# A fused transformer layer on eight cores: order of the first loads, of the late loads and of the Wd conversion

**Profiler page.** How to read it: one execution, slowest core, us unless ns; L and a number is a source line. 1 busy time by engine, 2 the same in 40 slices (tenths; PEclk the granted TensorE clock), 3 DMA queues, 4 the chain that set the end, 5 groups by cost and what they waited for, 6 DMA issues and landing times.

```text
span 1811.7 us, 25053 instructions; the slowest of 8 cores (1782.3 to 1811.7 us)
## 1 busy us (share of the span) xinstructions
PE 1720.1 (95%) x9840; PEld 884.1 (49%) x9840; DVE 810.7 (45%) x1035; ACT 417.0 (23%) x577; POOL 87.4 (5%) x110
## 2 busy tenths in 40 slices
PE   1899999999999999998798999999999999999999
PEld 1454555555555555554344545444554445444444
DVE  3645555555555555565547342224313442224323
ACT  1443444434333343343203110000110011000000
POOL 0000000000000000000140000000000000000000
PEclk9999999999999999999899999999999999999999
DMA  7724111130113111225475344245434544335413
GB/s 184 219 63 85 24 24 24 24 71 15 22 21 62 24 24 24 49 46 117 140 151 117 71 75 88 51 84 101 91 71 93 116 85 81 59 73 102 91 41 122
DMA packets 25801, 137.09 MB, mean 76 GB/s; under 512 B 3408, under 2 KB 3408, under 8 KB 14928
## 3 DMA queue, kind: packets, MB, share of 16 engines
q0 software_dynamic: 14688, 103.82, 30.7%
q1 hardware_dynamic: 10992, 31.60, 5.0%
HBM read 231.87 MB, written 7.34 MB: 132 GB/s over the span
## 4 chain that ended last, share of the span: by engine, by line
PE 89%; DMA 4%; DVE 3%; issue 3%; ACT 1%; DVEq 0%; POOLq 0%; ACTq 0%; SPq 0%
PE PS L877 28%; PE PS L759 28%; PE PS L890 15%; PE PS L801 4%; PE PS L835 4%; PE PS L818 4%; PE PS L852 3%; DMA AR<-x 3%; DMA AR<-wvp 1%; DVE SM L484 1%; PE PS L718 1%; PE PS L776 1%; ACT AR L664 0%; DMA AR<-wgp 0%; PE PS L803 0%
## 5 line engine op out<-in xcount | busy, mean ns | idle before, releaser
L759 PE MATMUL PS<-AR 128*128 128x512 bf16 (+1 forms) x2560 | 578.5, 375 | 0.0
L877 PE MATMUL PS<-AR 128*128 128x448 bf16 x2816 | 536.5, 353 | 12.6 <-DVE AR L562 11.8
L877 PEld LDWEIGHTS PS<-AR 128*128 128x128 bf16 x2816 | 275.4, 98 | 272.5 <-issue 17.8
L759 PEld LDWEIGHTS PS<-AR 128*128 128x128 bf16 x2560 | 242.3, 98 | 247.8 <-issue 5.1
L890 PE MATMUL PS<-AR 128*128 128x512 bf16 x1232 | 266.6, 379 | 1.3 <-DVE AR L562 1.3
L664 ACT ACTIVATE AR<-PS,SM 128x2048 bf16<-128x2048 f32 (+6 forms) x112 | 184.5, 1648 | 326.5 <-DVE SM L484 326.4
L484 DVE TENSOR_REDUCE SM<-PS 128x1 f32<-128x2048 f32 (+6 forms) x112 | 211.6, 1889 | 91.2 <-PE PS L803 87.6
L709 ACT ACTIVATE AR<-PS,SGP 128x448 f32<-128x448 f32 x88 | 55.8, 635 | 679.0 <-PE PS L877 679.0
L512 DVE COPY AR<-PS 128x1024 bf16<-128x1024 bf16 x224 | 132.0, 589 | 160.2 <-PE PS L818 159.6
L890 PEld LDWEIGHTS PS<-AR 128*128 128x128 bf16 x1232 | 120.5, 98 | 146.6 <-issue 1.7
L573 DVE TENSOR_TENSOR AR<-AR,PS 128x512 f32<-128x512 f32 x112 | 77.0, 688 | 222.8 <-PE PS L890 222.8
(11 more groups left out here) (44 smaller groups left out, 630.6 us busy)
## 6 DMA issues: line engine op xcount, KB each, us to landing
AR<-wgp POOLq DMA_DIRECT2D x22, 1024.0 KB, 7.5
AR<-wup POOLq DMA_DIRECT2D x22, 1024.0 KB, 7.8
AR<-x SPq DMA_DIRECT2D x16, 1024.0 KB, 6.8
AR<-wdp POOLq DMA_DIRECT2D x8, 1536.0 KB, 9.9
AR<-wdp POOLq DMA_DIRECT2D x8, 1280.0 KB, 8.8
AR<-wvp POOLq DMA_DIRECT2D x4, 2048.0 KB, 13.4
AR<-wkp POOLq DMA_DIRECT2D x16, 512.0 KB, 5.0
AR<-wqp POOLq DMA_DIRECT2D x16, 512.0 KB, 5.1
```

The source lines that it names most:

```text
L759: mm = t.matmul(out, lhs, rhs, start=(c == 0), stop=(c == NCH - 1))
L877: mm = t.matmul(bank(2 * up + p % 2)[:, 0:r.qw], w[:, w0:w0 + 128], m.at[:, c0:c0 + r.qw], start=(c == 0), stop=(c == NCH - 1))
```

**Old kernel.**

| what | value |
|---|---|
| median of 3 runs | 1815.95 us (1810.27 to 1817.45) |
| the profiled execution | 1813.27 us, span of its slowest core (core 7) 1811.7 us |
| spans of cores 0, 2, 4, 6 | 1782.3, 1786.6, 1785.4, 1783.8 us |
| spans of cores 1, 3, 5, 7 | 1810.2, 1806.0, 1805.3, 1811.7 us |
| TensorE busy, core 7 | 1720.1 us, 95% of the span |
| VectorE, ScalarE, GpSimd busy, core 7 | 810.7, 417.0, 87.4 us |
| first Wv load issued, core 0 and core 7 | 3.18 and 9.30 us |
| transposes of the third tile begin on TensorE, core 7 | 45.41 us |
| DMA busy share, core 7, 30 to 60 us and 70 to 140 us | 0.92 and 0.33 |

**Task.**

```python
x = x + attn(layernorm(x))   # 16 heads of 128, causal, x is (4, 2048, 2048) float32
x = x + ffn(layernorm(x))

# attn(X):
Q = (X @ Wq.T + bq) * scale; K = (X @ Wk.T + bk) * scale; V = X @ Wv.T + bv
attn = softmax(where(causal, Q @ K.T, -inf))
return (attn @ V) @ Wo.T + bo
# ffn(x), weights int32 0..255, hidden size 5632:
gate = silu(x @ ((wq_gate - 128) * s_gate[:, None]).T)
up = x @ ((wq_up - 128) * s_up[:, None]).T
return (gate * up) @ ((wq_down - 128) * s_down[:, None]).T
```

**Modification.** The first two x tiles, the identity and the first Wv block are loaded ahead of the branch, which asks for the same addresses in both roles, so the role `last` gets a new map of its memory (kept out below, but for its first lines). Wv comes in four quarters with a semaphore each; the V products of tiles 0 and 1 are made quarter by quarter. The first three tiles are normalised as soon as their own statistics are there. Wk waits for the fifth x tile, Wq for the seventh, bo for the second Wv block. At the end of attention the residual's first quarter is loaded alone, then Wo's block 1, then the residual's other quarters, then the first W_gate and W_up blocks. A Wd quarter is converted behind the gated products of a slice and the conversion of the next W_up block, instead of ahead of the slice's products.

```diff
@@ Role first
-         fa=[[], [("v", 0, 0)], [("v", 0, 1)], [("v", 0, 2)], [("v", 0, 3), ("k", 0, 0)],
-             [("v", 0, 4), ("q", 0, 0)], [("v", 0, 5), ("k", 0, 1)], [("v", 0, 6), ("q", 0, 1)],
-             [("v", 0, 7), ("k", 0, 2), ("q", 0, 2), ("v", 0, 8)]],
+         fa=[[], [("v", 0, 0), ("v", 0, 1)], [], [("v", 0, 2)], [("v", 0, 3)], [("v", 0, 4)],
+             [("v", 0, 5), ("k", 0, 0)], [("v", 0, 6), ("k", 0, 1)],
+             [("v", 0, 7), ("q", 0, 0), ("q", 0, 1), ("k", 0, 2), ("q", 0, 2), ("v", 0, 8)]],
@@ Role last
-         fa=[[], [("v", 0, 0)], [("v", 0, 1)], [("v", 0, 2)], [("v", 0, 3)], [("v", 0, 4), ("k", 0, 0)],
-             [("v", 0, 5)], [("v", 0, 6)], [("v", 0, 7), ("k", 0, 1)], [("v", 0, 8)], [("v", 0, 9)],
+         fa=[[], [("v", 0, 0), ("v", 0, 1)], [], [("v", 0, 2)], [("v", 0, 3)], [("v", 0, 4)],
+             [("v", 0, 5), ("k", 0, 0)], [("v", 0, 6)], [("v", 0, 7), ("k", 0, 1)], [("v", 0, 8)], [("v", 0, 9)],
...
@@ map of role last
-            xa=f32(0, 57344), h1=b16(0, 65536), vt=[b16(94208, 16384), b16(126976, 16384)],
+            xa=f32(0, 57344), h1=b16(0, 65536), vt=[b16(65536, 16384), b16(81920, 16384)],
...
+        def load_x(s, m, i):
+            s.dma_start(out=m.xt[i % 4], in_=x_in.ap()[i * 128:(i + 1) * 128, :]).then_inc(xl[i % 4], 16)
+
         def sp_share(s, r, m):
-            s.dma_start(out=IDT.ap(), in_=id_in.ap()).then_inc(c_id, 16)
-            for i in range(r.nt):
+            for i in range(2, r.nt):
                 if i == 2:
-                    s.wait_ge(wvl, 16)
+                    s.wait_ge(wvl[2], 16)
                 if i >= 4:
                     s.wait_ge(ln_nm, i - 3)
-                s.dma_start(out=m.xt[i % 4], in_=x_in.ap()[i * 128:(i + 1) * 128, :]).then_inc(xl[i % 4], 16)
-                if i == 2:
+                load_x(s, m, i)
+                if i == 3:
...
-                if i == 5:
+                if i == 8:
...
             s.wait_ge(pj_mm, r.npj)
             for dm in range(4):
+                if dm == 1:
+                    s.wait_ge(wol[1], 16)
                 s.dma_start(out=res(r, m, dm), in_=rows[:, :, dm * 512:(dm + 1) * 512]).then_inc(rl[dm], 16)
...
         def load_wv(g, m, b):
-            g.dma_start(out=m.wv, in_=wv_in.ap()[:, b * 8192:(b + 1) * 8192]).then_inc(wvl, 16)
+            for q in range(4):
+                c0 = b * 8192 + q * 2048
+                g.dma_start(out=m.wv[:, q * 2048:(q + 1) * 2048], in_=wv_in.ap()[:, c0:c0 + 2048]).then_inc(wvl[q], 16)
...
         def pool_share(g, r, m):
-            load_wv(g, m, 0)
-            g.wait_ge(xl[3], 16)
+            g.wait_ge(xl[0], 32)
             load_wk(g, m, 0)
+            g.wait_ge(xl[2], 32)
             load_wq(g, m, 0)
-            g.dma_start(out=m.bo, in_=bo_in.ap()).then_inc(c_bob, 16)
...
             load_wv(g, m, 1)
+            g.dma_start(out=m.bo, in_=bo_in.ap()).then_inc(c_bob, 16)
...
             g.wait_ge(pj_mm, r.npj)
+            g.wait_ge(rl[0], 16)
             load_wo(g, m, 1)
+            g.wait_ge(rl[3], 16)
             load_gu(g, r, m, 0)
...
         def dve_share(v, r, m):
             v.memset(sm(40), EPS).then_inc(eps_set, 1)
-            v.wait_ge(xl[0], 16)
-            dve_stats(v, 0, m.xt[0])
-            dve_aggr(v, 0, BNS.ap()[:, 0:24])
-            for i in range(r.nt):
+            for i in range(4):
+                dve_x_stats(v, m, i)
+                if i < 3:
+                    dve_norm(v, m, i, m.xt[i])
+            for i in range(3, r.nt):
                 if i + 1 < r.nt:
...
+                    dve_x_stats(v, m, i + 1)
                 dve_norm(v, m, i, m.xt[i % 4])
...
                     if n:
                         dve_convert_gu(v, m, 2 * n + 2)
-                    if n - r.gs[grp] < 3:
-                        dve_convert_wd(v, r, m, grp, n - r.gs[grp])
-                    if n - r.gs[grp] == 2:
-                        dve_convert_wd(v, r, m, grp, 3)
                     dve_a(v, r, m, n)
                     dve_convert_gu(v, m, 2 * n + 3)
+                    i, last = n - r.gs[grp], r.gs[grp + 1] - r.gs[grp] - 1
+                    for q in range(4):
+                        if i == min(q, last):
+                            dve_convert_wd(v, r, m, grp, q)
...
         def pe_proj_chunks(t, r, m, f, ca, cb):
...
+                    if part == 0 and c % 4 == 0:
+                        t.wait_ge(wvl[c // 4], 16 * (h + 1))
...
         def pe_share(t, r, m):
             t.wait_ge(c_id, 16)
-            for i in range(r.nt):
+            pe_transpose_tile(t, m, 0)
+            pe_transpose_tile(t, m, 1)
+            t.wait_ge(ln_ev, 2)
+            pe_proj_chunks(t, r, m, ("v", 0, 0), 0, 4)
+            t.wait_ge(ln_ev, 4)
+            for q in range(4):
+                if q:
+                    pe_proj_chunks(t, r, m, ("v", 0, 0), 4 * q, 4 * q + 4)
+                pe_proj_chunks(t, r, m, ("v", 0, 1), 4 * q, 4 * q + 4)
+            for i in range(2, r.nt):
...
         def sp_program(s):
+            load_x(s, first, 0)
+            s.dma_start(out=IDT.ap(), in_=id_in.ap()).then_inc(c_id, 16)
+            load_x(s, first, 1)
             with s.If(s.partition_id() % 2 == 0):
...
         def pool_program(g):
+            load_wv(g, first, 0)
             with g.If(g.partition_id() % 2 == 0):
```

More of the change, by code:

```diff
@@ L234, in build_nc @@
         rl = [sem(f"res_loaded{dm}") for dm in range(4)]
-        wql, wkl, wvl = sem("wq_loaded"), sem("wk_loaded"), sem("wv_loaded")
+        wql, wkl = sem("wq_loaded"), sem("wk_loaded")
+        wvl = [sem(f"wv_loaded{q}") for q in range(4)]
         wol = [sem(f"wo_loaded{c}") for c in range(4)]
@@ L295, in build_nc @@
         last = Maps(
-            xa=f32(0, 57344), h1=b16(0, 65536), vt=[b16(94208, 16384), b16(126976, 16384)],
[L297 to L306, removed]
+            xa=f32(0, 57344), h1=b16(0, 65536), vt=[b16(65536, 16384), b16(81920, 16384)],
+            kb=[b16(98304 + i * 4096, 4096) for i in range(2)], qb=[b16(106496 + i * 1792, 1792) for i in range(2)],
+            pb=[b16(110080 + i * 4096, 4096) for i in range(2)],
+            at=b16(118272, 28672), xt=[f32(a, 8192) for a in (118272, 126464, 134656, 171520)],
+            wk=b16(146944, 4096), wq=b16(151040, 4096), wv=b16(155136, 16384),
+            pt=[b16(171520, 16384), b16(187904, 9216)], bo=b16(200192, 4096),
+            wo=[b16(a, 16384) for a in (65536, 155136, 81920, 171520)],
+            gu=[b16(a, 8192) for a in (57344, 98304, 146944)],
+            wd=[b16(a, 12288) for a in (65536, 155136, 81920, 171520)], sd=b16(94208, 4096),
+            gh=[f32(a + i * 1792, 1792) for a in (77824, 167424) for i in range(2)],
+            a=[b16(183808 + i * 1792, 1792) for i in range(9)] + [b16(110080 + i * 1792, 1792) for i in range(3)])
         def neg_max(k, i):
@@ L469, in dve_aggr, with dve_x_stats @@
             v.bn_aggr(SM.ap()[:, 32 + 2 * (i % 2):34 + 2 * (i % 2)], bns).then_inc(ln_ag, 1)
+        def dve_x_stats(v, m, i):
+            v.wait_ge(xl[i % 4], 16 * (i // 4 + 1))
+            dve_stats(v, i, m.xt[i % 4])
+            dve_aggr(v, i, BNS.ap()[:, i % 2 * 24:(i % 2 + 1) * 24])
         def dve_norm(v, m, i, xap):
@@ L576, in dve_share @@
             v.memset(sm(40), EPS).then_inc(eps_set, 1)
-            v.wait_ge(xl[0], 16)
-            dve_stats(v, 0, m.xt[0])
-            dve_aggr(v, 0, BNS.ap()[:, 0:24])
-            for i in range(r.nt):
+            for i in range(4):
[3 more added lines that the diff above has]
+            for i in range(3, r.nt):
                 if i + 1 < r.nt:
-                    v.wait_ge(xl[(i + 1) % 4], 16 * ((i + 1) // 4 + 1))
-                    dve_stats(v, i + 1, m.xt[(i + 1) % 4])
-                    dve_aggr(v, i + 1, BNS.ap()[:, (i + 1) % 2 * 24:((i + 1) % 2 + 1) * 24])
+                    dve_x_stats(v, m, i + 1)
                 dve_norm(v, m, i, m.xt[i % 4])
-                if i == 3:
+                if i == 4:
                     v.wait_ge(c_bq, 16)
@@ L676, in act_share @@
             act_std(a, 0)
+            act_std(a, 1)
             for i in range(r.nt):
-                if i + 1 < r.nt:
+                if 1 <= i < r.nt - 1:
                     act_std(a, i + 1)
                 act_ln_out(a, r, m, i)
-                if i == 4:
+                if i == 6:
                     a.wait_ge(bqk_set, 2)
@@ L738, in pe_proj_half, with pe_proj_chunks @@
                 else:
-                    if part == 0:
-                        t.wait_ge(wvl, 16 * (h + 1))
                     if h == 0:
                         t.wait_ge(ln_ev, 2 * (part + 1))
-            for c in range(8 * half, 8 * half + 8):
+            pe_proj_chunks(t, r, m, f, 8 * half, 8 * half + 8)
+        def pe_proj_chunks(t, r, m, f, ca, cb):
+            kind, h, part = f
+            n = r.pj[f]
+            for c in range(ca, cb):
                 if kind == "k":
@@ L759, in pe_proj_half @@
```

(2 more changed lines are left out.)

**Forecast.** TensorE, 95% busy on the slowest core, was taken to bind, so only its idle stretches on an odd core could be won. About 16, 10 and 8 us sum to 34, of which 32 were taken: 1784 us, range 1773 to 1799.

**Outcome.** Change in run time: -1.7%.

The changed kernel took 1781.23 and 1782.56 us in its two undisturbed runs, against 1815.15 us before (median of 4); the ratio is 0.9827, 95% interval 0.9806 to 0.9847.

What follows compares the result with a forecast made beforehand.

Steps and rivals of the forecast that it cites:

- The feed-forward part: Gate and up matmuls: TensorE's 11.8 us of waits in 7 places, most behind Wd conversions, would shrink by about 8 us.
- The start: Before the first scores: earlier loads and tiles would win 12 + 2.5 + 3.5, less 1 to 3 for new gaps, about 16 us.
- an earlier third tile: At the start: the third tile's transposes at about 33 us instead of 45.4, counted as 12 us.
- the gaps behind it: At the start: the 5.5 us of gaps behind the third tile would be halved, counted as 2.5 us.
- a V product made ahead: At the start: one V product (3.45 us) would be done earlier, counted as 3.5 us.
- The other part named for the start: Wk, Wq and bo, 3 MB of reads sharing DMA engines with x's 16.03 us stretch, now come later; no separate gain given.
- The end of attention: The residual's first quarter, loaded alone, lands before it is wanted: about 10 us, with the slower clock behind the idle time.
- The way to the other side: W_gate and later Wo loads late for the output projection, Wk starving the front: waits of 20 us each would give 1824.

**Why the prediction was right, and what was wrong in it.**

The forecast was 1784 us, within 3 us of the undisturbed runs (1781.23 and 1782.56). The reason is the one it gave: TensorE binds, only its idle stretches on an odd core count, and the change shortens them in three places. But each place was mis-sized: 16, 10 and 8 us were forecast, 13.2, 4.6 and 12.7 measured (means over the four odd cores). That the sum came so close is luck: the errors cancelled.

**The main cause.** Of the 30.6 us by which the odd cores end earlier, 12.7 lie in the feed-forward part, 13.2 ahead of the first scores, 4.6 in attention. With Wd's conversion alone put back, the feed-forward stage took 818.3 us again (818.7 before, 806.0 with the change). With the first loads alone put back behind the branch on the core's number, scores began at 131.8 us instead of 125.2 (125.2 to 126.4 in four kernels whose start is that of the changed one). With the late loads alone put back, attention took 765.7 us instead of 760.1.

**The feed-forward part: right mechanism, too small.** The forecast took 8 of the 11.8 us for which the gate and up matmuls waited on VectorE on core 7, and gave no reason for leaving the rest. All of them went, because the conversion fits behind a slice's gated products: 14.45 us lie there before the next one is due, and VectorE is idle for almost 7 of them. Each wait also costs a little more than it shows: a slice that takes 24.21 us elsewhere took 27.82 with the longest wait, 3.45 us, in it. Core 7 won 14.7 us; there the first 24 us of the stage had a granted clock of 0.93 before and 1.00 after, which makes an estimate of 24 × 0.07 = 1.7 us of it. No run ties this to the conversion: the clock of that stretch lay between 0.93 and 0.96 on the four odd cores before, between 0.95 and 1.00 after.

**The start: right sum, wrong picture.** The forecast was 12 us for an earlier third tile, 2.5 for the gaps behind it, 3.5 for a V product made ahead. On core 7 the third tile's transposes came at 41.98 us, not at 33: 3.4 us earlier than before instead of 12. The step that failed is that only data held the first V products. Three quarters of Wv were there at 22.04 us and the last at 25.1, but after 4 matmuls at 26.30 the other 28 began only at 34.62, because ScalarE, which works in the order of its program, had the standard deviation of the third tile ahead of the evacuation of the second, and so waited for the third x tile, which landed at 29.3. With these two operations swapped, the V products ran from 26.22 us on without that gap. What the forecast put too low made up for much of it: both gaps behind the third tile (5.5 us on core 7) went and not half of them, and with them the slower clock that followed (0.66 granted between 60 and 70 us before, 1.00 after, a mean of stretches at 1.2 and at 2.4 GHz), in which 16 transposes took 1.86 us instead of 1.05 and 32 V and K matmuls 9.15 instead of 7.07. On core 7 the sum is 3.4 + 3.45 for the V product ahead + 5.5 + 2.9 for the clock, less a new gap of 2 us behind the third tile: 13.3 us, as measured there (138.23 to 124.93). Nor would the third tile at 33 us have brought the rest: with the swap it came at 34.52 us, and the scores only 1.3 to 2.5 us earlier, as VectorE had the fourth tile normalised no sooner than 42.2 us. The early issue alone is worth 5.3 to 6.5 us. It did so through Wv and the later x tiles, not through the first one: this landed at 8.0 us, but VectorE's own program began at 13.14 us on core 7 (6.69 with the loads behind the branch), so the first tile was transposed at 19.60 us, and at 19.86 with the loads behind the branch. The other part named for the start, Wk, Wq and bo behind the x tiles, is worth 2.0 to 3.2 us (with them early again the scores began at 128.4 us); the rest of the 13.2 was not taken apart.

**The end of attention: given back in part.** The forecast took away the 9.2 us for which TensorE waited, by way of VectorE, for the residual, and added slower clock: 10 us. The wait for the residual did vanish. What the forecast put at nothing is GpSimd's addition of bo. In GpSimd's program it stands behind the issue of W_gate, which now waits for the residual's last quarter, so the addition fell on another slot of attention. There it held one of VectorE's scalings of the probabilities: 7.65 us on core 7 instead of some 0.6, ending 0.37 us behind the addition, and TensorE idle for 6.59 us. With the addition alone moved behind the last scores, attention took 752.7 us instead of 760.1 and the kernel 1773.4 to 1775.2 us. So the collision costs 7.4 us, and without it this part would have won 12.0 us (764.7 to 752.7), not 4.6. The slower clock is in it: between 870 and 880 us core 7 was granted 0.66 of the clock, in and behind the wait, and 1.00 with the addition moved. The kernel before already paid for a shorter form of the collision (a scaling of 3.25 to 3.81 us), which the forecast passed over; what that cost was not measured alone. The Trainium skill, in SBUF — State Buffer, section "Who interferes with whom", has the rule: VectorE in a mode that uses two ports shares a port pair with GpSimd, and whoever comes second is blocked for the whole instruction. That the scaling runs in such a mode no run shows. The trace agrees in the end time, 0.36 to 0.37 us behind the addition on all four odd cores. It agrees too in that operations with an operand in PSUM did not change beside the addition: copies kept their 0.69 us in the kernel before and where one core escaped the collision. It doesn't show that whoever starts first wins: the scaling's record on core 7 begins at 866.12, 0.30 us ahead of the addition's at 866.42, and yet it was the one held (the same on core 7 of the kernel with Wk, Wq and bo loaded early again: 0.26 us ahead, held for 7.60). Spans on GpSimd are rough, so this isn't a refutation.

**The way to the other side** (the late W_gate and Wo loads starving the output projection, Wk starving the front) did not come about: the output projection took 86.4 us before and after, and from 45.06 us to the scores TensorE has no gap of a microsecond, so none for Wk.

**What to carry to other kernels.**

Look for the wait that ends last in each stage, and then ask of every engine in the chain behind it what stands ahead in its own order: an operation that waits for the next tile, put ahead of one that this tile needs, cost 6.4 us here and looked like missing data. A long operation of GpSimd on SBUF isn't free just because GpSimd is idle: place it where VectorE works from PSUM or not at all. And when a load is made to wait, look at what stands behind it in the same engine's program, for that moves too. Work with slack, such as a weight's conversion, goes right behind the last operation that a busy engine waits for, never ahead of it.

**What the runs showed that was not expected.**

- Behind the branch at the start, GpSimd's first load was issued at 9.24 to 12.21 us on the odd cores, and at 3.18 us on core 0, which takes the other side; ahead of it, at 1.58 to 1.59 us. SyncE's first load behind its branch was issued at 2.94 to 2.96 us on the odd cores and at 2.63 on core 0, but the issue took 2.8 to 3.5 us on the odd cores and 0.39 on core 0. The traces don't show why.
- With the loads of SyncE and GpSimd ahead of the branch, VectorE did its first operation at 11.67 to 14.06 us on the odd cores; with the same program for VectorE and these loads behind the branch, at 6.06 to 6.95 us. The first x tile, landed at 8.0 us on core 7, lay waiting. What this costs no run shows.
- A scaling of 0.55 us on VectorE becomes 4.70 to 7.65 us when GpSimd's 6.98 us addition on SBUF runs beside it; copies and additions with an operand in PSUM in the same time don't change (0.69 and 0.68 us). Whether a core meets it hangs on a microsecond: one odd core in each of two executions escaped it, with attention at 752.3 us.
